# A two-layer GRU with a mixture of experts on one core: the gate's silu product moves from GpSimd to VectorE, and ScalarE's copy of the gate goes

## The diff under test

ScalarE's sigmoid now signals by itself, and its copy of the gate is gone. VectorE forms the silu product in the odd slot, behind the accumulation of an earlier expert, reading the gate from its PSUM bank; GpSimd's product is gone. The gate bank is free for the next expert's products when VectorE's product has ended (silu_ready takes the place of gate_read). The special case of the last expert's silu product, which VectorE had already, goes into the common function.

```diff
--- before.py
+++ after.py
@@ -245,7 +245,6 @@
         share = sb("share", [D, 2, E])
         shares = sb("shares", [D, E])
         sig = sb("sig", [D, 2, F])
-        gate_c = sb("gate_c", [D, 2, F])
         silu = sb("silu", [D, 2, F])
         hidden = sb("hidden", [D, 2, F])
         hidden_hi = sb("hidden_hi", [D, 2, F], F16)
@@ -351,9 +350,8 @@
         gu_lo_ready = sem("gu_lo_ready")
         gate_ready = sem("gate_ready")
         up_ready = sem("up_ready")
-        gate_read = sem("gate_read")
         silu_ready = sem("silu_ready")
-        last_silu_ready = sem("last_silu_ready")
+        sig_ready = sem("sig_ready")
         hidden_ready = sem("hidden_ready")
         hidden_hi_ready = sem("hidden_hi_ready")
         hidden_lo_pool = sem("hidden_lo_pool")
@@ -516,7 +514,7 @@
                         pe.wait_ge(o_lo_ready, chunk + 1)
                     if isinstance(chunk, int) and chunk == 0:
                         pe.wait_ge(gu_lo_ready, PIECES * (e + 1))
-                    wait_count(pe, gate_read, j)
+                    wait_count(pe, silu_ready, j)
                 else:
                     wait_count(pe, hidden_ready, j)
                 for f, product in ((n // 3, n % 3) for n in range(3 * FB)):
@@ -533,7 +531,7 @@
                     bank = p_y
                     if is_last(chunk, e):
                         bank = p_gate
-                        pe.wait_ge(gate_read, CHUNKS * E)
+                        pe.wait_ge(silu_ready, CHUNKS * E)
                     elif blocks[0] == 0:
                         wait_count(pe, acc_ready, j)
                     if blocks[0] == 0:
@@ -770,10 +768,8 @@
                     if part == 0:
                         act.wait_ge(gate_ready, j + 1)
                         wait_count(act, silu_ready, j - 1)
-                        act.activation(sig[:, e % 2, :], p_gate[:, :], ACT.Sigmoid, scale=MOE_UNSCALE)
-                    else:
-                        act.activation(gate_c[:, e % 2, :], p_gate[:, :], ACT.Copy, scale=MOE_UNSCALE)\
-                            .then_inc(gate_read, 1)
+                        act.activation(sig[:, e % 2, :], p_gate[:, :], ACT.Sigmoid, scale=MOE_UNSCALE)\
+                            .then_inc(sig_ready, 1)
 
             def high_of_hidden(c, s):
 
@@ -934,10 +930,7 @@
                 if is_chunk(chunk):
                     j = chunk * E + e
                     dve.wait_ge(up_ready, j + 1)
-                    if is_last(chunk, e):
-                        dve.wait_ge(last_silu_ready, 1)
-                    else:
-                        dve.wait_ge(silu_ready, j + 1)
+                    dve.wait_ge(silu_ready, j + 1)
                     if in_drain(chunk, e) and j - 2 >= DRAIN_FROM:
                         dve.wait_ge(hidden_lo_dve, j - 1 - DRAIN_FROM)
                     else:
@@ -955,11 +948,16 @@
                     dve.tensor_tensor(hidden_lo[:, e % 2, :], hidden[:, e % 2, :], hidden_hi[:, e % 2, :],
                                       ALU.subtract).then_inc(hidden_lo_dve, 1)
 
-            def last_silu():
-
-                dve.wait_ge(gate_read, CHUNKS * E)
-                dve.tensor_tensor(silu[:, (E - 1) % 2, :], gate_c[:, (E - 1) % 2, :], sig[:, (E - 1) % 2, :],
-                                  ALU.mult).then_inc(last_silu_ready, 1)
+            def silu_of_gate(c, s):
+
+                chunk, e, _ = expert_of(c, s)
+                if is_chunk(chunk):
+                    j = chunk * E + e
+                    dve.wait_ge(sig_ready, j + 1)
+                    wait_count(dve, hidden_ready, j - 1)
+                    dve.scalar_tensor_tensor(out=silu[:, e % 2, :], in0=p_gate[:, :], scalar=MOE_UNSCALE,
+                                             in1=sig[:, e % 2, :], op0=ALU.mult, op1=ALU.mult)\
+                        .then_inc(silu_ready, 1)
 
             def max_of_y(h):
 
@@ -1120,8 +1118,7 @@
                     add_expert(c, s)
                     if end == START + 1:
                         low_of_hidden(c, s)
-                    if end == START - 1:
-                        last_silu()
+                    silu_of_gate(c, s)
                 if s in (START + 1, START + 3) and is_chunk(c - 1):
                     router(c, s - START)
                 if expert_of(c, s)[2] == 0:
@@ -1255,15 +1252,6 @@
                     pool.tensor_tensor(hidden_lo[:, e % 2, :], hidden[:, e % 2, :], hidden_hi[:, e % 2, :],
                                        ALU.subtract).then_inc(hidden_lo_pool, 1)
 
-            def silu_of_gate(c, s):
-                chunk, e, part = expert_of(c, s)
-                if is_chunk(chunk) and part == 1 and not is_last(chunk, e):
-                    j = chunk * E + e
-                    pool.wait_ge(gate_read, j + 1)
-                    wait_count(pool, hidden_ready, j - 1)
-                    pool.tensor_tensor(silu[:, e % 2, :], gate_c[:, e % 2, :], sig[:, e % 2, :], ALU.mult)\
-                        .then_inc(silu_ready, 1)
-
             def slot(c, s):
                 if isinstance(c, int) and c * STEPS + s == COND_POOL:
 
@@ -1292,7 +1280,6 @@
                     for e in down_of(c, s - 1):
                         low_of_down(e)
                 low_of_hidden(c, s)
-                silu_of_gate(c, s)
                 if s == START + 6 and is_chunk(c - 2):
                     pool.wait_ge(acc_ready, (c - 1) * E)
                     pool.tensor_copy(x1_tok[:, bass.ds(c - 2, 1), :].rearrange("p a d -> p (a d)"), acc[:, 1, :])\
```

## What the kernel has to compute

```python
# layer 0: a GRU over time in two layers, then a mixture of experts
mixed = tanh(x @ W_in.T + b_in + ctx)
h1 = gru(mixed, Wih0, Whh0, bih0, bhh0)
h2 = gru(h1, Wih1, Whh1, bih1, bhh1)
gated = sigmoid(ctx @ W_gate.T + b_gate) * h2 + h2
o = gated @ W_out.T + b_out
weights = normalised top 2 of softmax(o @ W_router.T)        # 8 experts
for e in range(8):                                           # every expert on every token
    gate = silu(o @ W_gate[e].T); up = o @ W_up[e].T         # 512 wide
    acc += weights[e] * ((gate * up) @ W_down[e].T)
x = x + acc
# layer 1: a low-rank adapted linear layer made from the condition, then a quantised FFN
layer = base + x_a @ x_b.T                                   # one 128 x 128 matrix per sequence
y = x + x @ layer
x = x + qlinear(gelu(qlinear(y, w1, b1)), w2, b2)            # scales from the largest absolute value
```

## Where the time went without the edit

| | |
|---|---|
| time, median of 3 runs | 363.88 us (363.48 to 364.84) |
| span of the profiled execution, first to last instruction | 362.6 us (its own device time is not given) |
| mean granted TensorE clock | 0.947 of full speed |
| busy: TensorE | 307.2 us (85%) |
| busy: VectorE | 288.3 us (79%) |
| busy: ScalarE | 200.1 us (55%) |
| busy: GpSimd | 196.9 us (54%) |

### Profiler output for the unedited kernel

One profiled execution on the slowest core, in us unless ns is written; L12 is line 12 of the kernel. 1 busy time (PEld: TensorE's weight loads), 2 busy tenths in 40 slices (PEclk: granted clock), 3 DMA queues, 4 the chain that ended last, 5 costly groups with the idle time before them and its releaser, 6 DMA issues.

```text
span 362.6 us, 14164 instructions
## 1 busy us (share of the span) xinstructions
PE 307.2 (85%) x5242; PEld 261.1 (72%) x5242; DVE 288.3 (79%) x994; ACT 200.1 (55%) x694; POOL 196.9 (54%) x295
## 2 busy tenths in 40 slices
PE   2898779989989998998999899989989971588993
PEld 1787628888879887887888798878879761587322
DVE  6578894788997898889889878998999880486466
ACT  5475443556655666665666556656656661253442
POOL 5013553576666766776676666667667750350013
PEclk9999999999998999999999989999999997599667
DMA  6992000000000000000000000000000000000001
GB/s 189 420 407 107 2 3 1 2 2 5 2 5 2 0 0 0 0 0 0 0 0 0 0 0 0 0 0 0 0 0 0 3 3 1 0 2 2 0 0 60
DMA packets 3219, 11.02 MB, mean 30 GB/s; under 512 B 364, under 2 KB 1268, under 8 KB 2936
## 3 DMA queue, kind: packets, MB, share of 16 engines
q1 hardware_dynamic: 3192, 10.66, 7.7%
HBM read 10.13 MB, written 0.52 MB: 29 GB/s over the span
## 4 chain that ended last, share of the span: by engine, by line
POOL 36%; issue 32%; PE 17%; DVE 10%; ACT 2%; POOLq 1%; DMA 1%; SPq 0%; DVEq 0%; ACTq 0%
POOL silu L1264 18%; POOL hidden_lo L1255 15%; POOL gated L1287 3%; DVE parts L894 2%; PE p_n L603 2%; PE p_rz L480 2%; PE p_gu L524 2%; PE p_ym L587 1%; DVE p_n L884 1%; PE p_rz L487 1%; DVE ffn_q L1220 1%; DVE addends L888 1%; DMA gru_f<-gru 1%; PE p_rz L595 1%; ACT factors L726 1%
## 5 line engine op out<-in xcount | busy, mean ns | idle before, releaser
L524 PE MATMUL p_gu<-o_hi,gu_hi 128*128 (+1 forms) x512 | 98.8, 228 | 15.0 <-DVE hidden L945 14.8
L524 PE MATMUL p_gu<-o_hi,gu_lo 128*128 (+1 forms) x512 | 98.4, 228 | 0.0
L524 PE MATMUL p_gu<-o_lo,gu_hi 128*128 (+1 forms) x512 | 98.3, 228 | 0.0
L1264 POOL TENSOR_TENSOR silu<-gate_c,sig 128x512 f32<-128x512 f32 x63 | 80.6, 1280 | 17.9 <-ACT gate_c L775 8.6
L1287 POOL TENSOR_TENSOR gated<-state,gain 128x8 f32<-128x8 f32 x128 | 26.1, 204 | 106.9 <-DVE state L898 106.9
L524 PEld LDWEIGHTS p_gu<-o_hi,gu_hi 128*128 128x128 f16 x512 | 52.9, 103 | 19.4 <-DVE hidden L945 16.1
L480 PE MATMUL p_rz<-parts,gru_hi 128*128 128x8 f16 x512 | 46.8, 171 | 23.3 <-DVE parts L894 22.7
L480 PEld LDWEIGHTS p_rz<-parts,gru_hi 128*128 128x128 f16 x512 | 36.0, 98 | 39.5 <-DVE parts L894 33.2
L1255 POOL TENSOR_TENSOR hidden_lo<-hidden,hidden_hi 128x512 f16<-128x512 f32 x55 | 63.7, 1158 | 0.0
L726 ACT ACTIVATE factors<-p_rz 128x32 f32<-128x32 f32 (+1 forms) x133 | 28.3, 212 | 58.0 <-PE p_rz L487 55.8
L888 DVE TENSOR_TENSOR addends<-z_gate,state 128x16 f32<-128x16 f32 (+1 forms) x133 | 58.0, 436 | 0.0
(11 more groups left out here) (221 smaller groups left out, 908.9 us busy)
## 6 DMA issues: line engine op xcount, KB each, us to landing
gu_f<-gate_up SPq DMA_DIRECT2D x8, 512.0 KB, 14.1
down_f<-down SPq DMA_DIRECT2D x1, 2048.0 KB, 16.3
c_w<-cond_w SPq DMA_DIRECT2D x1, 1024.0 KB, 7.6
gru_f<-gru SPq DMA_DIRECT2D x2, 384.0 KB, 4.5
ffn_sb<-ffn SPq DMA_DIRECT2D x1, 576.0 KB, 10.2
x_tok<-x_tok SPq DMA_DIRECT2D x1, 512.0 KB, 19.4
out<-down_f SPq DMA_DIRECT2D x4, 128.0 KB, 2.0
xT_sb<-xT SPq DMA_DIRECT2D x1, 448.0 KB, 5.0
```

The costliest lines, as they stand in the source:

```text
L524: last = pe.matmul(bank_[:, f * D:(f + 1) * D], (gu_hi, gu_lo, gu_hi)[product][:, e, w], (x_hi, x_hi, x_lo)[product], start=product == 0, ...
L1264: pool.tensor_tensor(silu[:, e % 2, :], gate_c[:, e % 2, :], sig[:, e % 2, :], ALU.mult)\
```

## Forecast, written ahead of the run

The prediction took VectorE's step-to-step chain, TensorE and GpSimd to bound the loop closely. It summed 363.9 + 16 (loop) - 8 (behind the recurrence) = 372 us, range 360 to 383.

## Measured

The kernel now needs 2.6% less time.

The changed kernel took 354.18 us (median of 4 runs, 352.87 to 356.03) against 364.02 us for the kernel before, measured anew beside it (4 runs): ratio 0.9736, 95% interval 0.9696 to 0.9775, so faster by some 10 us. The forecast was 8 us slower.

A forecast was written before the change was run, and what follows sets the result against it.

The forecast's parts named there:

- the drain, sized at minus 8 us: Behind the recurrence: silu product no longer behind GpSimd's all-reduce, only part of VectorE's 12.01 us stall counted, shorter expert chains; minus 8 us.
- the loop, sized at plus 16 us: In the recurrence's loop: TensorE's later gate products cost 0.3 us per expert over some 55 experts; plus 16 us.
- The three mechanisms of the forecast: In the loop: VectorE's new product delays the scan about 0.35 us, line 888 loses about 0.35, TensorE waits for the bank.
- VectorE's new product against the blocking that goes: In the loop: product of about 0.69 us starts the scan about 0.35 later, line 888 loses about 0.35; nearly cancel.
- TensorE's wait for the gate bank: In the loop: next gate products wait from 183.22 until about 183.98, 0.75 us partly hidden; 0.3 us per expert remains.
- The way to the other side: All-reduce's result there at 302.53, drain loses some 14 us, loop loses only 8 through slack: 358 us; faster given 0.22.
- The blocking: In the loop: line 888 ends when GpSimd's silu product ends, delaying the recurrence; the change removes about 0.35 us of it.

## Afterwards

### Why the prediction was wrong: the stall behind the recurrence went whole, and the loop lost little

**The main cause.** The kernel became faster because its last eight experts no longer wait for GpSimd. In the kernel before, GpSimd's all-reduce of the FFN weights' maxima stood in program order ahead of one expert's silu product (the sigmoid of the gate times the gate), with 5.65 us of idle time before it and 7.50 us behind it; VectorE waited 12.01 us for that product. With only a copy in the all-reduce's place, which leaves the reduction out, and nothing else changed, the kernel before took 350.93 us, 13.0 less. With VectorE's product given to the last eight experts alone it took 349.34 us, 14.6 less. With both the change and the copy the last eight experts took 29.8 us, as with the change alone: nothing of the stall was left.

**The step that failed first: the drain, sized at minus 8 us.** It counted only part of the stall, because VectorE needs the all-reduce's result one step later and would wait there. The drain (from the recurrence's last step to the last expert's accumulation) is in fact 13.7 us shorter: 29.8 us against 43.5. The idle 7.5 us between the all-reduce's record and the next silu product were read as the all-reduce still at work. They aren't: after the change the weights' step, which needs the result, runs 1.9 us after the record's end with no wait ahead of it, and with VectorE's product given to the last eight experts alone it began 0.09 us after that end. The idle time belongs to what GpSimd does next. After the change it still shows, at the next GpSimd instruction that isn't a copy, in GpSimd's timeline:

```profile
305.71 0.29 POOL L1285 COPY x_tok<-acc 128x128 f32<-128x128 f32 x1 [1.45 <-DVE acc L986]
324.57 0.29 POOL L1285 COPY x_tok<-acc 128x128 f32<-128x128 f32 x1 [18.56 <-DVE acc L986]
331.98 0.30 POOL L1333 TENSOR_SCALAR gelu_bias<-first_sb,out_step 128x4 f32<-128x4 f32 x1 [7.13 <-issue]
```

Here 7.13 us pass ahead of a small product whose last input was ready by 329.3 us; no expert stands behind it.

Of the stall's cost, 11.5 us lie in one place: two successive hidden products began 14.0 us apart before (297.4 and 311.4) and 2.5 after (301.5 and 304.0). Some 2.1 us more come from the six experts behind it (17.3 us from that product to the last one, against 15.2). With only a copy in the all-reduce's place, and GpSimd's products still there, these six took 15.5 us, so some 1.8 us of the 2.1 go with the stall and not with the shorter chain of an expert. TensorE's clock has a part in these. The columns of the windows below are the stretch, its length, busy time and instructions of PE, PEld, DVE, ACT and POOL, the granted clock, and DMA; the first two rows are of before, the last of after.

```profile
300.00:312.00 12.00, 0.35 (x7) 0.18 (x4) 0.62 (x2) 0.80 (x2) 2.33 (x3) 0.66 0.00 0
312.00:334.00 22.00, 19.74 (x246) 18.50 (x246) 17.39 (x34) 9.84 (x18) 6.55 (x7) 0.88 0.01 1
```

```profile
304.00:325.00 21.00, 18.59 (x269) 17.27 (x266) 18.69 (x40) 8.21 (x15) 0.84 (x3) 1.00 0.01 2
```

TensorE did next to nothing for 12 us, the granted clock of this stretch was 0.66, and the products behind the stall began at the lower level, 1.2 GHz (0.11 us from one to the next, against 0.055 at 2.4 GHz). After the change the granted clock was 1.00 throughout.

**The second failed term: the loop, sized at plus 16 us.** It lost about 4. The three mechanisms of the forecast are there; the size of one wasn't.

- *VectorE's new product against the blocking that goes: said to nearly cancel, and they do.* With GpSimd's product left out of the loop and nothing added to VectorE, the 96 steps of six whole chunks took 179.5 us; with VectorE's product in its place, and the copy of the gate kept, 196.2; with GpSimd's product, 196.9 in two runs that had the loop of before (197.7 in the profile of the kernel before itself). So either product costs some 17 us in these steps. The new product moved the scan behind it by 0.27 us (0.87 us after the accumulation's start, 0.60 before), where the forecast had about 0.35.
- *TensorE's wait for the gate bank: it is there, and it is the whole loss.* With the copy of the gate back in the changed kernel, so that the bank is free early, the 96 steps took 196.2 instead of 200.5 us and the kernel 348.18 us. But the forecast put 0.3 us on every one of some 55 experts, although it expected the wait to show where the next layer's input products follow. Step by step (the time from one step's parts to the next, median of six chunks) only three of a chunk's eight expert slots lose: 2.21 against 1.92, 2.13 against 1.88 and 2.13 against 1.88 us. They are three of the four slots where the second layer's input products follow the gate products; the fourth falls beside a long router step (2.45 us before, 2.46 after) and loses nothing (1.90 us before, 1.88 after): there the gate products begin 0.92 us before the step's parts, in the three that lose only 0.35 to 0.44 us. The two slots with no input products of either layer change by 0.02 us at most (1.89 to 1.89 and 1.88 to 1.90), one of them with gate products just as late (0.44 us).
- *What was overlooked:* in the other two expert slots of a chunk the first layer's input products stand ahead of the gate products in TensorE's program, and fill the wait. TensorE's timeline in such a slot of the changed kernel has only a short gap between them, 0.14 us:

```profile
182.41 0.25 PE L446 MATMUL p_n<-mix_lo,gru_hi 128*128 x1
182.46 0.25 PE L447 MATMUL p_n<-bias_on,bias_parts 128*128 128x64 f16 x1
182.85 0.23 PE L522 MATMUL p_gu<-o_hi,gu_hi 128*128 x1
```

There the step is 1.93 against 1.88 us in one slot, and unchanged within 0.01 us in the other. The forecast's 0.3 us for every expert left no room for slots like these: three slots of eight lose 0.25 to 0.29 us each.

**The way to the other side was named.** The forecast's rival (the all-reduce's result is there when its record ends, the drain loses some 14 us, the loop loses only 8, 358 us) has the right mechanism in both halves, and the right size for the drain. It had been given a chance of 0.22 for being faster; the trace of before couldn't rule between the two readings, since there the weights' step came behind the late product in any case.

**The blocking.** In the kernel before, VectorE's small product of line 888, a link of the recurrence's chain, lasts 0.56 us and ends with GpSimd's silu product; without that it lasts 0.17 us. Over the 96 steps line 888 took 44.7 us before and 26.7 us with GpSimd's silu product left out of the loop, and two groups of the router's instructions (the gap and the shares of the top two) 13.4 and 4.4 us. The 26.7 us are still more than 96 times 0.17: GpSimd's other product in the loop, for the low half of the hidden values, holds line 888 too (mean 0.41 us beside it), before and after the change. The hidden product, which reads one operand from PSUM and one from SBUF, took 0.69 us beside a GpSimd instruction of 1.16 us and 0.68 us with GpSimd idle. The Trainium skill's page "GPSIMD Engine Reference", section "8. Key points", says that GpSimd shares its SBUF interfaces with VectorE and that there is contention with VectorE instructions in a two-port mode or with two SBUF inputs. This case's traces agree for line 888 and for the router's gap (0.95 against 0.16 us), both with two SBUF inputs.

### What to carry to other kernels

Before you price the removal of an instruction, look at what its engine does ahead of it in program order: here GpSimd, which works in program order, handed its idle stretches to whatever stood next, and moving the instruction to another engine took the whole stretch off the path at once. Idle time named "issue" behind a special instruction isn't to be read as that instruction's running time unless a consumer of its result waits so long; here the consumer found the result in place. And a wait on a bank costs only where the waiting engine has nothing else in front of it and no slack behind it, so read it slot by slot; keeping the cheap early copy that frees the bank, on an engine with room, was worth some 6 us (354.18 to 348.18), 4.3 of them in the 96 steps of the loop and 1.0 behind the recurrence.

### What the runs showed of the hardware

- GpSimd's all-reduce over the partitions, whose record is 0.37 us long (0.63 in one profile), came with idle time on both sides in all five profiles that have it (before, after, VectorE's product behind the recurrence alone, no GpSimd product in the loop, copy of the gate back). Ahead of it lay 5.58 to 5.87 us, counted from the end of the GpSimd instruction in front, whether its input came 0.6 us into that stretch (before) or 2.9 us (after): a wait for that input doesn't set its length. Ahead of the next GpSimd instruction that wasn't a copy lay 7.00 to 7.63 us. With a copy in the all-reduce's place both were gone. A copy of 128 x 128 ran right behind the all-reduce's record, at 301.99 us after 301.73, where VectorE had the last experts' product alone. That code is loaded in these stretches, there and back, would fit and wasn't shown: the DMA queues hold as many packets in the kernel before as with the copy in it (3219), so the profile has no transfer for it.
- The Trainium skill's page "GPSIMD Engine Reference", section "2.1 Instruction dispatch", gives about 6 us for the first call of a freshly loaded GpSimd kernel, with no instruction in the profile to show for it. The stretch ahead of the all-reduce agrees with that in size, at 5.58 to 5.87 us.
- One GpSimd product of 1.27 us per expert, on an engine that was busy for 54% of the span, held the loop by some 17 us in 96 steps, through VectorE's small products that end when it ends.
